# Layer-0 attention by pairs of heads: plain scores as 64-row matmuls side by side, one maximum per two banks, values once per step of 512 queries

**Profile.** How to read it: one execution, slowest core, us unless ns; L and a number is a source line. 1 busy time by engine, 2 the same in 40 slices (tenths; PEclk the granted TensorE clock), 3 DMA queues, 4 the chain that set the end, 5 groups by cost and what they waited for, 6 DMA issues and landing times. The chain is left out here.

```text
span 1104.3 us, 17294 instructions
## 1 busy us (share of the span) xinstructions
PE 934.2 (85%) x5816; PEld 614.2 (56%) x5816; DVE 711.8 (64%) x1254; ACT 488.4 (44%) x634; POOL 165.1 (15%) x102
## 2 busy tenths in 40 slices
PE   0778999999889187899999988948988975998895
PEld 0544545454479163455545457937975454897445
DVE  5798888881184769888878028355575286557438
ACT  1313555557822031455555863123344653334554
POOL 8130010130040603001032004024001100000300
PEclk9998999999999699899999999969998997999898
DMA  4354031200010145404020004082001001000000
GB/s 120 50 98 121 1 57 23 40 2 2 1 39 2 40 67 87 116 1 73 7 40 1 2 1 39 1 192 53 1 1 39 1 21 58 1 1 1 1 1 39
DMA packets 28315, 39.83 MB, mean 36 GB/s; under 512 B 14912, under 2 KB 20928, under 8 KB 27456
## 3 DMA queue, kind: packets, MB, share of 16 engines
q1 hardware_dynamic: 27072, 35.49, 15.2%
q0 software_dynamic: 1152, 3.15, 1.8%
HBM read 17.38 MB, written 4.19 MB: 20 GB/s over the span
## 5 line engine op out<-in xcount | busy, mean ns | idle before, releaser
L393 ACT ACTIVATE p_sb<-ps 128x1024 f32<-128x1024 f32 x256 | 248.5, 1022 | 201.0 <-PE ps L668 201.0
L490 DVE TENSOR_REDUCE mx<-ps 128x1 f32<-128x512 f32 x384 | 262.2, 690 | 54.3 <-PE ps L642 53.3
L642 PE MATMUL ps<-k_stack,q_stack 128*128 128x512 f32 x512 | 218.0, 452 | 30.4 <-DVE mq L496 17.6
L642 PEld LDWEIGHTS ps<-k_stack,q_stack 128*128 128x128 f32 x512 | 92.3, 190 | 137.7 <-DVE mx L490 53.3
L668 PE MATMUL ps<-q_stack,k_stack 128*128 128x512 f32 x512 | 164.6, 410 | 0.0
L682 PE MATMUL ps<-p_sb,v_sb 128*32 128x256 f32 x2048 | 155.3, 389 | 0.8 <-ACT p_sb L393 0.8
L668 PEld LDWEIGHTS ps<-q_stack,k_stack 128*128 128x128 f32 x512 | 91.8, 190 | 36.4 <-ACT p_sb L393 18.0
L682 PEld LDWEIGHTS ps<-p_sb,v_sb 128*32 128x32 f32 x2048 | 44.4, 108 | 73.4 <-issue 62.4
L496 DVE TENSOR_REDUCE mq<-ps 128x1 f32<-128x1024 f32 x64 | 72.6, 1211 | 1.8 <-PE ps L642 1.8
L585 PE MATMUL ps<-ident,xn 128*128 128x128 f32 x96 | 20.8, 374 | 60.3 <-DVE xn L459 60.3
L519 DVE RECIPROCAL rs<-ps 128x16 f32<-128x16 f32 x16 | 4.1, 258 | 88.9 <-PE ps L690 88.9
(11 more groups left out here) (259 smaller groups left out, 1824.8 us busy)
## 6 DMA issues: line engine op xcount, KB each, us to landing
q_stack<-qk_hi SPq DMA_DIRECT2D x64, 64.0 KB, 2.3
k_stack<-qk_hi SPq DMA_DIRECT2D x64, 64.0 KB, 2.4
k_stack<-qk_lo SPq DMA_DIRECT2D x64, 64.0 KB, 2.4
q_stack<-qk_lo SPq DMA_DIRECT2D x64, 64.0 KB, 2.3
w_raw<-in_L_ffn_w_dram SPq DMA_DIRECT2D x4, 1024.0 KB, 6.5
h_mid<-h SPq DMA_DIRECT2D x2, 1024.0 KB, 4.5
h_next<-h_mid SPq DMA_DIRECT2D x2, 1024.0 KB, 4.9
u_h<-h_mid SPq DMA_DIRECT2D x2, 1024.0 KB, 5.7
```

The source lines that it names most:

```text
L393: act.activation(p_sb[:, n % 2, 2 * jp:2 * jp + 2, :], ps[:, 2 + 2 * jp:4 + 2 * jp, :], ACT.Exp, scale=SCALE).then_inc(p_set, 1)
L490: dve.tensor_reduce(mx[:, g % 2, n:n + 1], ps[:, u % (RING if u < AHEAD else 2), :], AX.X, ALU.max).then_inc(s_max, 1)
L642: pe.matmul(ps[:, u % ring, :], q_stack[0:KR, slot, t * P:(t + 1) * P], k_stack[0:KR, slot, kh * BANK:(kh + 1) * BANK], start=True, stop=T ...
```

**Timings so far.**

| | before |
|---|---|
| time, median of 3 (us) | 1105.69 (1105.46 to 1108.58) |
| profiled execution: span (us) | 1104.3 |
| TensorE busy | 934.2 us, 85% |
| VectorE busy | 711.8 us, 64% |
| ScalarE busy | 488.4 us, 44% |
| plain scores on TensorE (L642), busy | 218.0 us, x512 |
| transposed scores on TensorE (L668), busy | 164.6 us, x512 |
| values on TensorE (L682), busy | 155.3 us, x2048 |
| maxima of one bank (L490) and two (L496), busy | 262.2 us, x384 and 72.6 us, x64 |
| exponentials (L393), busy | 248.5 us, x256 |

**Reference program.**

```python
h = tok_W[x]
qkv = layernorm(h) @ qkv_w + qkv_b            # [2, 1024, 768]
q, k, v = moveaxis(qkv.reshape(b, n, 3, 16, 16), 2, 0)
attn = softmax(einsum('bnhd,bmhd->bhnm', q, k) * 16 ** -0.5)
h = h + einsum('bhnm,bmhd->bnhd', attn, v).reshape(b, n, c) @ proj_w + proj_b
...                                            # feed-forward of layer 0, layer 1
```

**Modification.** Heads go in pairs. The first head of a pair sits in rows 0 to 63 of its slot and the second in rows 64 to 127, so a plain matmul uses 64 rows alone, and two of them (one for each head) are issued one after the other into two adjacent banks; one reduction over both banks gives two columns of `mx`. Banks 0 to 3 serve as two such places, used in turn, also for turning the maximum. A step covers two heads by 128 keys by all 1024 queries: four transposed matmuls over three banks used in turn, an exponential for each bank (512 columns in place of 1024), and four value matmuls of 512 queries into one bank, two steps later. The number of steps stays 64 in a sequence; 24 pairs of plain matmuls come ahead of them and two more in each step, until the 128 are through after 52 steps. The probabilities have four buffers in place of two, the stacks eight slots in place of ten, and the maximum's rows are turned and loaded eight times in a sequence in place of four. On the DMA queue of SyncE the first rows of the maximum come behind the stacks of all eight slots and the loads of w1 and w2. The diff shows the new side; removed lines are those of the functions above.

```diff
+    SLOTS = 8
+    USES = HEADS // SLOTS
     KR = 128
...
+    STEPS = TT
+    NST = HP * STEPS
+    LEAD = 8
+    RING = HP * PU + HP
+    ST_BANKS = (4, 5, 6)
+    PV_BANK = 7
+    PBUF = 4
+    LAG = 2
+    def made(n):
+        return min(HP * PU, PU + LEAD + 2 * n)
+    def place(a):
+        return a + max(0, (a - PU - 2) // PU + 1)
...
+    def values_at(n):
+        hp, kt = n // STEPS, n % STEPS
+        if hp and kt == LAG:
+            return []
+        last = n - LAG
+        return [m for m in ([last - 1, last] if hp and kt == LAG + 1 else [last]) if 0 <= m < NST]
     ctx = ExitStack()
...
...
...
+                def load_stacks(hp):
+                    for hd in (2 * hp, 2 * hp + 1):
+                        g, j, slot = hd // GH, hd % GH, hd % SLOTS
+                        if hd < SLOTS:
+                            sp.wait_ge(qk_l, b * G * TB + TB * (g + 1))
+                        else:
+                            sp.wait_ge(st_mm, b * 4 * NST + 4 * STEPS * (hp - SLOTS // 2 + 1))
+                        at_row = 64 * (hd % 2)
+                        q = slice(j * HD, (j + 1) * HD)
+                        k = slice(64 + j * HD, 64 + (j + 1) * HD)
+                        for r, (qp, kp) in enumerate(((qk_hi, qk_hi), (qk_hi, qk_lo), (qk_lo, qk_hi), (qk_lo, qk_lo))):
+                            rows = slice(at_row + r * HD, at_row + (r + 1) * HD)
+                            sp.dma_start(q_stack[rows, slot, :].bitcast(F32), qp[q, g, :].bitcast(F32)).then_inc(slot_in[slot], 16)
+                            sp.dma_start(k_stack[rows, slot, :].bitcast(F32), kp[k, g, :].bitcast(F32)).then_inc(slot_in[slot], 16)
+                def load_neg_max(hp):
+                    sp.wait_ge(ring, b * RING + place_of_turn(hp) + 1)
+                    for hh in range(2):
+                        slot = (2 * hp + hh) % SLOTS
+                        for row, src in ((64 * (1 - hh), nm_hi), (64 * (1 - hh) + 1, nm_lo)):
+                            sp.dma_start(
+                                q_stack[row:row + 1, slot:slot + 1, :].bitcast(F32).rearrange("o s (t c) -> o (s t) c", c=P),
+                                src[hh * TT:(hh + 1) * TT, :].bitcast(F32),
+                            ).then_inc(nm_in, 16)
+                for hp in range(SLOTS // 2):
+                    load_stacks(hp)
                 sp.wait_ge(v_mm, b * TT + TT)
                 sp.dma_start(w1_raw[:, :, :], w1.rearrange("(k p) n -> p k n", p=P)).then_inc(w12_in, 16)
                 sp.dma_start(w2_raw[:, :, :], w2.rearrange("(m p) n -> p m n", p=P)).then_inc(w12_in, 16)
...
+                    q_rest = q_stack[rest, :, :].bitcast(I32).rearrange("p (s two) n -> p two s n", two=2)[:, hh]
+                    k_rest = k_stack[rest, :, :].bitcast(F32).rearrange("p (s two) n -> p two s n", two=2)[:, hh]
                     pool.sem_inc(past, 1)
+                    pool.memset(q_rest, 0).then_inc(rows_set, 1)
+                    pool.wait_ge(rows_set, b * 4 + 2 * hh + 1)
                     pool.sem_inc(past, 1)
+                    pool.memset(k_rest, 1.0).then_inc(rows_set, 1)
...
+                def copy_out(hp):
+                    act.wait_ge(pv_mm, b * NST + (hp + 1) * STEPS)
+                    act.activation(ot_sb[:, hp % 2, :], ps[:, PV_BANK, :], ACT.Copy).then_inc(ot_set, 1)
+                for n in range(NST):
+                    for i in range(4):
+                        c = 4 * n + i
+                        act.wait_ge(st_mm, b * 4 * NST + c + 1)
+                        if n >= PBUF and i == 0:
+                            act.wait_ge(pv_mm, b * NST + n - PBUF + 1)
+                        act.activation(p_sb[:, n % PBUF, i, :], ps[:, ST_BANKS[c % 3], :], ACT.Exp, scale=SCALE).then_inc(p_set, 1)
+                    if n >= STEPS and n % STEPS == LAG - 1:
+                        copy_out(n // STEPS - 1)
+                copy_out(HP - 1)
...
+                def max_unit(a):
+                    hp, t, kh = a // PU, a // TB % TT, a % TB
+                    x_ = place(a)
+                    dve.wait_ge(s_mm, b * RING + x_ + 1)
+                    dve.tensor_reduce(mx[:, hp % 2, :, t, kh:kh + 1].rearrange("p a o -> p (a o)"),
+                                      ps[:, 2 * (x_ % 2):2 * (x_ % 2) + 2, :], AX.X, ALU.max).then_inc(ring, 1)
+                    if a % PU == PU - 1:
+                        dve.wait_ge(ring, b * RING + x_ + 1)
+                        dve.tensor_tensor(mq[:, :, :], mx[:, hp % 2, :, :, 0], mx[:, hp % 2, :, :, 1], ALU.max).then_inc(m_set, 1)
+                    if hp and a % PU == 1:
+                        neg_max(hp - 1)
+                    if a == HP * PU - 1:
+                        neg_max(HP - 1)
+                def neg_max(hp):
+                    x_ = place_of_turn(hp)
+                    bank = 2 * (x_ % 2)
+                    if hp:
+                        dve.wait_ge(nm_in, (b * HP + hp) * NMD)
+                    dve.wait_ge(s_mm, b * RING + x_ + 1)
+                    dve.tensor_scalar(nm_hi[:, :], ps[0:2 * TT, bank, 0:P], -1.0, None, ALU.mult).then_inc(nm_half, 1)
+                    dve.wait_ge(nm_half, b * HP + hp + 1)
+                    dve.scalar_tensor_tensor(out=nm_lo[:, :], in0=ps[0:2 * TT, bank, 0:P], scalar=-1.0,
+                                             in1=nm_hi[:, :].bitcast(F32), op0=ALU.mult, op1=ALU.subtract).then_inc(ring, 1)
...
+                def norm_out(hp):
+                    dve.wait_ge(ot_tr, b * HP + hp + 1)
+                    if hp:
+                        dve.wait_ge(o_norm, b * HP + hp)
+                    view = ps[:, PV_BANK, :].rearrange("p (t j c) -> p t j c", t=TT, j=2)
                     then(dve.reciprocal(rs[:, :, :], view[:, :, :, HD]))
                     settle()
+                    dve.tensor_tensor(xn[:, :, 2 * hp * HD:2 * (hp + 1) * HD].rearrange("p t (j c) -> p t j c", j=2),
+                                      view[:, :, :, 0:HD], rs[:, :, :].unsqueeze(3).broadcast_to([P, TT, 2, HD]),
                                       ALU.mult).then_inc(o_norm, 1)
...
+                for a in range(made(0)):
+                    max_unit(a)
+                for n in range(NST):
+                    for a in range(made(n), made(n + 1)):
+                        max_unit(a)
+                    if n >= STEPS and n % STEPS == LAG:
+                        norm_out(n // STEPS - 1)
+                norm_out(HP - 1)
...
+                def score_pair(a):
+                    hp, t, kh = a // PU, a // TB % TT, a % TB
+                    x_ = place(a)
+                    if a % PU == 0:
+                        for hh in range(2):
+                            hd = 2 * hp + hh
+                            pe.wait_ge(slot_in[hd % SLOTS], (b * USES + hd // SLOTS + 1) * HIW)
+                    if a == 0:
+                        pe.wait_ge(qk_l, b * G * TB + G * TB)
+                    if x_ >= 2:
+                        pe.wait_ge(ring, b * RING + x_ - 1)
+                    for hh in range(2):
+                        half = slice(64 * hh, 64 * hh + 64)
+                        slot = (2 * hp + hh) % SLOTS
+                        ins = pe.matmul(ps[:, 2 * (x_ % 2) + hh, :], q_stack[half, slot, t * P:(t + 1) * P],
+                                        k_stack[half, slot, kh * BANK:(kh + 1) * BANK], start=True, stop=True)
+                    ins.then_inc(s_mm, 1)
+                    if hp and a % PU == 1:
+                        turn_max(hp - 1)
+                    if a == HP * PU - 1:
+                        turn_max(HP - 1)
+                def turn_max(hp):
+                    x_ = place_of_turn(hp)
+                    pe.wait_ge(ring, b * RING + x_ - 1)
+                    pe.wait_ge(m_set, b * HP + hp + 1)
+                    pe.transpose(ps[0:2 * TT, 2 * (x_ % 2), 0:P], mq[:, :, :].rearrange("p a c -> p (a c)"), ident[:, :]).then_inc(s_mm, 1)
+                def score_t(n, i):
+                    hp, kt, c = n // STEPS, n % STEPS, 4 * n + i
+                    qb, hh = i // 2, i % 2
+                    slot = (2 * hp + hh) % SLOTS
+                    if n == 0 and i == 0:
+                        pe.wait_ge(rows_set, b * 4 + 4)
                         pe.wait_ge(v_set, b * 2 + 2)
+                    if kt == 0 and i == 0:
+                        pe.wait_ge(nm_in, (b * HP + hp + 1) * NMD)
+                    if c >= 3:
+                        pe.wait_ge(p_set, b * 4 * NST + c - 2)
+                    pe.matmul(ps[:, ST_BANKS[c % 3], :], k_stack[0:KR, slot, kt * P:(kt + 1) * P],
+                              q_stack[0:KR, slot, :].rearrange("p (t two c) -> p two t c", two=2, c=P)[:, qb],
+                              start=True, stop=True).then_inc(st_mm, 1)
+                def values(n):
+                    hp, kt = n // STEPS, n % STEPS
+                    if kt == 0 and hp:
+                        pe.wait_ge(o_norm, b * HP + hp)
```

(120 more changed lines are left out.)

127 lines of the change are left out of this document (14 added, 113 removed).

**Effect.** Change in run time: -0.77%.

The changed kernel takes 1098.22 us (median of four runs, 1095.43 to 1099.33) against 1106.06 us before (median of four; the table ahead of the change has 1105.69 for three of them): ratio 0.9923, 95% interval 0.9905 to 0.9941, about 8 us less. The profiled execution has a span of 1095.0 us against 1104.3.

What follows compares the result with a forecast made beforehand. TensorE was taken to set the pace where the change acts, with VectorE and ScalarE close. Steps of 146 and 29 us plus 10 gave 185 against 203; with 3 us ahead, 21 per batch, 42 for two: 1064 us, range 1035 to 1100.

Steps and rivals of the forecast that it cites:

- the forecast had them at 175: Steps of one sequence: 52 with scores at 2.8 us (146 us) and 12 without at 2.4 (29).
- The values were priced: Value matmuls of a step on TensorE: about 1.07 us in one block, plus 0.3 for a switch of tile shape.
- the 0.3 for one switch: TensorE's step: 0.3 us charged beside the values for one switch of tile shape, not two.
- TensorE sets the pace where the change acts: Steps with plain scores: TensorE, not the maximum, sets the pace, busy 19.98 of 20 us from 180 to 200 us.
- Step with plain scores 2.8 us: 52 steps of a batch: plain scores 0.5, values 1.07, switch 0.3, transposed scores 0.92, about 2.8 us against 3.38.
- Step without them 2.4 us, by ScalarE's work at 0.6 us for each of four exponentials: 12 steps of a batch without plain scores: ScalarE's halved tiles take 4 x 0.6 = 2.4 us in place of 2.04.
- Turns and output bank 10 us: Between a batch's steps: one output bank and eight turns in place of four add some 10 us.
- Ahead of the stage 3 us better: Prologue: 48 units instead of 76 free some 16 us of VectorE; after waiting for the maximum's rows, 3 us counted.
- The strongest way to the other side, matmuls one after the other or a change of shape that eats the saving: Steps with plain scores: no net saving, step near 3.3 us, kernel about 1112 us; chance given for slower 0.11.

**Why the prediction was wrong.**

**Forecast: 42 us faster, 1064 us. Measured: 8 us faster, 1098.2 us.** The sign was right and the time lies inside the range that was given, 1035 to 1100, at its very end, but the size was five times too large. It rested on a stage (the steps of one sequence, with the turns of the maximum between them) that would shrink from 203 to 185 us. The stage took 201.9 us before and 203.1 after. Its steps did get shorter, from 197 to 186.5 us in all, but the forecast had them at 175; and what stands between the steps grew from 5 to 17 us, where the forecast had 10. The 8 us come from an earlier start of the stage.

The values were priced 0.17 too high (a step of 3.04 us less eight 128-row scores at 0.23 leaves 1.2 for them with both their changes, and the 0.3 for one switch is shown by no run), which hid half of the miss. Values once took two changes out of a step and plain pairs put two in. With the plain matmuls over 128 rows again, the step was 3.04 us and the kernel 1100.7 us, so the part of the change that halves TensorE's plain work (218.0 to 108.9 us busy) is worth 0.05 us in a step. With the pairs split by another score, which adds two changes of shape, the step grew by 0.41 us and the kernel by 35 us; the same split with 128-row matmuls, where no change of shape comes, left the step at 3.04 us. The Trainium skill, "TensorEngine Tiling (Array Packing)", Key Properties, says that switching the tiling mode, not only the tile, drains the engine; these runs agree and put 0.2 us on it at full clock.

**Second cause: the turns of the maximum.** The prediction gave 10 us to eight turns and the single output bank; what stands between the steps is 17 us (5 before). The transpose of a pair's maximum was issued where it had to wait for a reduction just begun: TensorE stood idle for 1.10 us and the step took 1.24 us more, in six steps of each sequence, and at the last turn it was idle for 2.60 us, and with this pause the granted clock fell to half for about 3 us. The kernel before has no idle time of TensorE above 0.8 us in either stage. With only that transpose issued later, behind the values, the kernel took 1077.2 us, 21 us less. That one placement was worth more than all that the change gained.

**Point by point.** *TensorE sets the pace where the change acts*: right for the steps with plain scores, before and after (19.98 and 19.89 of 20 us between 180 and 200 us). *Step with plain scores 2.8 us*: it is 2.985, short by 0.185 x 52 = 9.6 us in a sequence. *Step without them 2.4 us, by ScalarE's work at 0.6 us for each of four exponentials*: it is 2.61; ScalarE needs 2.06 for four exponentials in a row, and the rest is the fourth transposed score waiting for one of three banks (its weight load comes 0.66 us after the third's). That adds 2.5 us, and the term came near for another reason than the one given. When the pairs were moved from between the transposed scores, all steps met that wait and the kernel took 1131.5 us. *Turns and output bank 10 us*: 17. *Ahead of the stage 3 us better*: 7.4 and 5.4 us, so this term was too small. Fewer plain scores ahead of the steps mean an earlier first exponential (88.69 us in place of 96.09), and it still waited 6.15 us for the maximum's rows by DMA. These terms add up: 9.6 + 2.5 + 7 = 19 us lost in the stage against the forecast, and some 3 us won ahead of it, so 16 of the forecast 21 us are gone in each sequence. *The strongest way to the other side, matmuls one after the other or a change of shape that eats the saving, with a step near 3.3 us and 1112 us*: its second half is what happened, but the step came to 2.985 and not 3.3, mostly since the values with both their changes cost 1.2 us and not 1.37, and the earlier start brought the time below that of before.

**Where the step's 0.4 us came from.** Not from the values alone. Values in one piece on the kernel before took two changes of shape out, and left the step at 3.41 us and the kernel at 1107.1 (before: 1106.4), since VectorE then ran dry behind two single banks and TensorE waited 0.52 us for it. One reduction over two banks, with two such places, gives VectorE 2.36 us of work ahead. That this is what lets the shorter work on TensorE show is argued from the two traces; the reduction over two banks was not run by itself.

**What to carry to other kernels.**

Count the changes of matmul shape in a step before packing small matmuls side by side: here four matmuls side by side saved 0.45 us and the two changes around them cost 0.4. Put an instruction that waits for another engine where its input has had time to come: an engine that is 93% busy in its stage still lost 21 us of 1098 to seven transposes of each sequence issued about a block too early. And when a step gets cheaper, measure the stage from its first to its last instruction, not busy time: TensorE's busy time fell by 39 us here, and the stage by nothing.

**What the runs showed of the hardware.**

A change of tile shape between 128 by 128 and 64 by 128 cost TensorE about 0.2 us at full clock, in either direction: with such blocks in turn, two of them took 0.87 us, where their work is 2 x 0.23. Two 64-row matmuls, one on each half of the rows and each into a bank of its own, ran together (both began at 209.20 us, the next two at 209.54): a block of four took 0.67 us with its change of shape, where four of 128 rows in a row take 0.9. The Trainium skill, "TensorE: Matmul & The Clock Gate", part 3 on packing small matmuls, has matmuls on distinct row groups run concurrently, and the trace agrees. In the changed kernel the granted clock fell to half at each of the two pauses of 2.60 us, in stages that otherwise ran at full clock (once 2.0 us after TensorE fell idle, once 0.7 us after it had gone on), and stayed there for about 3 us (from 253 to 254 us it was 0.50, from 255 to 256 us 0.57); the twelve pauses of about 1.1 us left it at full. The length of the pause alone did not settle this: with the plain pairs moved beside the values the clock also fell about 0.5 us after three of the twelve pauses of 1.09 to 1.17 us, and with 128-row plain matmuls it fell at one of two pauses of 2.36 us and stayed at full at the other. The exponential of 512 columns took 598 ns alone and 1.09 us for two in a row, against 1.02 us for one of 1024.
